# Turned 32x32 squares pass from SBUF to SBUF on GpSimd's queue, and the statistics move behind the twelfth chunk

### What does this kernel compute?

```python
def _graph_conv(feats, adj, W, b):
    agg = adj @ feats
    cat = jnp.concatenate([feats, agg], axis=-1)
    return jax.nn.relu(jnp.einsum('nd,df->nf', cat, W) + b)
h = _graph_conv(x, adj, W1, b1)
out = jax.nn.relu(_graph_conv(h, adj, W2, b2) + h)
...
x = _layernorm(x + out, axis=-1)
```

### What was edited?

The four transfers into DRAM and the gather are replaced by sixteen transfers from `squares` straight to `row_in`, issued by GpSimd as soon as the squares are turned. `squares` has another layout. `normalize` is cut in two: `statistics` behind the twelfth chunk, the rest behind the thirteenth; ScalarE's part moves from behind the thirteenth to behind the fifteenth. The rows of a block are stored one block later, behind the fifth chunk load, and the waits at the ends of blocks move to where the buffers are written. One more block is unrolled ahead of the loops of SyncE, ScalarE and VectorE, and GpSimd's loop is unrolled whole.

```diff
-    SPREAD_AT = 8
-    GATHER_AT = 12
-    NORM_READY_AT = 10
-    NORM_AT = 12
-    OUT_AT = CHUNKS - 1
+    SPREAD_AT = 7
+    STATS_AT = 11
+    SHIFT_AT = 12
+    NORM_AT = 14
+    OUT_AT = 4
...
-        squares = sb("squares", [P, HALVES, BLOCK])
+        squares = sb("squares", [P, TILES, HALVES, P])
...
-            def spread_squares(b):
-                sp.wait_ge(squares_ready, HALVES * (b + 1))
-                for i in range(P // QUAD):
-                    at = pre_norm[b].rearrange("(g r) (f i c) -> i r f g c", r=QUAD, f=HALVES, c=QUAD)
-                    sp.dma_start(at[i],
-                                 squares[i * QUAD:(i + 1) * QUAD].rearrange("r f (g c) -> r f g c", c=QUAD)
-                                 ).then_inc(spread_stored, 16)
-            def gather_rows(b):
-                sp.wait_ge(spread_stored, 16 * (P // QUAD) * (b + 1))
-                sp.dma_start(row_in[:], pre_norm[b].rearrange("(t p) d -> p t d", p=P)
-                             ).then_inc(row_landed, 16)
...
-                    if c == OUT_AT and layer == 1 and not first:
-                        store_rows(b - 1)
+                    if c == OUT_AT and layer == 1 and not first and not isinstance(b, int):
+                        store_rows(b - 2)
...
-            def normalize(b):
-                dve.wait_ge(row_landed, 16 * (b + 1))
+            def statistics(b):
+                dve.wait_ge(row_landed, 16 * MOVES * (b + 1))
...
+            def normalize(b):
                 dve.wait_ge(rstd_ready, b + 1)
...
-                    if layer == 1 and not first and c == NORM_READY_AT:
+                    if layer == 1 and not first and c == STATS_AT:
+                        statistics(b - 1)
+                    if layer == 1 and not first and c == SHIFT_AT:
                         normalize(b - 1)
...
-                if layer == 1 and not first:
-                    dve.wait_ge(spread_stored, 16 * (P // QUAD) * b)
-                    dve.wait_ge(out_stored[0], 16 * b)
...
+            def spread_squares(b):
+                pool.wait_ge(squares_ready, HALVES * (b + 1))
+                if b:
+                    pool.wait_ge(norm_ready[0], b)
+                    pool.wait_ge(norm_ready[1], b)
+                for i in range(P // QUAD):
+                    for q in range(P // QUAD):
+                        at = row_in[q * QUAD:(q + 1) * QUAD].rearrange("r t (f i c) -> r t f i c",
+                                                                       f=HALVES, c=QUAD)
+                        squared = squares[i * QUAD:(i + 1) * QUAD, :, :, q * QUAD:(q + 1) * QUAD]
+                        pool.dma_start(at[:, :, :, i, :], squared).then_inc(row_landed, 16)
...
+            for b in range(LAST):
+                spread_squares(b)
+                rstd_rows(b)
```

More of the change, by code:

```diff
@@ L14, with graph_resnorm_kernel @@
 EPS = 1e-5
-def graph_resnorm_kernel(nc, adj_t, x_t, x_rows, w1, w2, b1, b2, ident, h_t, pre_norm, out):
+def graph_resnorm_kernel(nc, adj_t, x_t, x_rows, w1, w2, b1, b2, ident, h_t, out):
     BLOCKS, CHUNKS = adj_t.shape[:2]
@@ L38, in graph_resnorm_kernel @@
     QUAD = 32
+    MOVES = (P // QUAD) ** 2
     TURN_AT = 1
-    SPREAD_AT = 8
-    GATHER_AT = 12
-    NORM_READY_AT = 10
-    NORM_AT = 12
-    OUT_AT = CHUNKS - 1
+    SPREAD_AT = 7
[3 more added lines that the diff above has]
+    OUT_AT = 4
     SELF_AT = 11
@@ L154, in graph_resnorm_kernel @@
         squares_ready = sem("squares_ready")
-        spread_stored = sem("spread_stored")
         row_landed = sem("row_landed")
@@ L299, in _ @@
             load_block(1, 0, first=True)
-            with sp.Fori(1, BLOCKS) as b:
+            load_block(1, 1)
+            with sp.Fori(2, BLOCKS) as b:
                 load_block(1, b)
+            store_rows(LAST - 1)
             for j in (0, PAIR):
@@ L394, in normalize @@
             def normalize(b):
+                if not isinstance(b, int):
+                    act.wait_ge(out_stored[1], 16 * b)
                 act.wait_ge(shift_ready, b + 1)
@@ L437, in act_t_free @@
                     act.wait_ge(h_stored, 16 * b)
-                if layer == 1 and not first:
-                    act.wait_ge(out_stored[1], 16 * b)
             for j in range(CK):
@@ L448, in _ @@
             split_block(1, 0, first=True)
-            with act.Fori(1, BLOCKS) as b:
+            split_block(1, 1)
+            with act.Fori(2, BLOCKS) as b:
                 split_block(1, b)
-            act.wait_ge(out_stored[0], 16 * LAST)
+            for pair in range(2):
+                act.wait_ge(out_stored[pair], 16 * LAST)
             act.wait_ge(shift_ready, LAST + 1)
@@ L541, in turn_squares @@
                     dve.wait_ge(resid_ready, HALVES * b + half + 1)
-                    nc.vector.transpose(squares[:, half, :],
-                                        act_t[:, half, :]).then_inc(squares_ready, 1)
+                    nc.vector.transpose(squares[:, :, half, :], act_t[:, half, :].rearrange(
+                        "p (t n) -> p t n", n=P)).then_inc(squares_ready, 1)
             def residual_piece(piece, half):
@@ L598, in normalize @@
                                                op0=ALU.mult, op1=ALU.mult).then_inc(shift_ready, 1)
+                if not isinstance(b, int):
+                    dve.wait_ge(out_stored[0], 16 * b)
                 for j in range(PAIR):
@@ L656, in _ @@
             split_block(1, 0, first=True)
-            with dve.Fori(1, BLOCKS) as b:
+            split_block(1, 1)
+            with dve.Fori(2, BLOCKS) as b:
                 split_block(1, b)
@@ L672, in _, with rstd_rows @@
         def _(pool):
-            nc.gpsimd.memset(minus_half[:], -0.5).then_inc(minus_half_ready, 1)
-            pool.wait_ge(minus_half_ready, 1)
-            with pool.Fori(0, LAST) as b:
+            def spread_squares(b):
[9 more added lines that the diff above has]
+                        pool.dma_start(at[:, :, :, i, :], squared).then_inc(row_landed, 16)
+            def rstd_rows(b):
                 pool.wait_ge(eps_ready, b + 1)
@@ L678, in _ @@
                                         op=ALU.pow).then_inc(rstd_ready, 1)
+            nc.gpsimd.memset(minus_half[:], -0.5).then_inc(minus_half_ready, 1)
+            pool.wait_ge(minus_half_ready, 1)
+            for b in range(LAST):
+                spread_squares(b)
+                rstd_rows(b)
+            pool.wait_ge(norm_ready[1], LAST)
             for piece in range(2):
@@ L885 @@
     h_t = nc.dram_tensor("h_t", arrays["x_t"].shape, F32).ap()
-    pre_norm = nc.dram_tensor("pre_norm", (blocks - 1, BLOCK, d), F32).ap()
     out = nc.dram_tensor("out", (blocks, 2, P, BLOCK // P // 2, d), F32, kind="ExternalOutput").ap()
-    graph_resnorm_kernel(nc, h_t=h_t, pre_norm=pre_norm, out=out, **ins)
+    graph_resnorm_kernel(nc, h_t=h_t, out=out, **ins)
     got = run_bass_kernel_spmd(nc, [arrays], core_ids=[0]).results[0]["out"]
```

### Where does the old version spend its time?

How to read it: one execution, slowest core, us unless ns; L and a number is a source line. 1 busy time by engine, 2 the same in 40 slices (tenths; PEclk the granted TensorE clock), 3 DMA queues, 4 the chain that set the end, 5 groups by cost and what they waited for, 6 DMA issues and landing times.

```text
span 801.7 us, 10358 instructions
## 1 busy us (share of the span) xinstructions
PE 792.4 (99%) x3591; PEld 658.3 (82%) x3591; DVE 425.7 (53%) x487; ACT 343.6 (43%) x365; POOL 8.8 (1%) x14
## 2 busy tenths in 40 slices
PE   9999999999999999999999999999999999999997
PEld 7888888888888888888888888887888888887876
DVE  6854444444454354544544556546565654656563
ACT  6744444444444444444435334343443434333441
POOL 0000000000000000000000000000000000000000
PEclk9999999999999999999999999999999999999999
DMA  9964655546546464464655667696876768687661
GB/s 334 390 234 160 214 176 176 195 157 209 184 156 211 157 209 157 168 224 159 207 171 211 208 169 260 253 287 235 257 262 181 260 248 284 235 262 258 180 248 47
DMA packets 82513, 172.29 MB, mean 215 GB/s; under 512 B 35008, under 2 KB 40256, under 8 KB 82496
## 3 DMA queue, kind: packets, MB, share of 16 engines
q1 hardware_dynamic: 81920, 171.53, 62.7%
q10 hardware_dynamic: 576, 0.52, 0.2%
HBM read 159.98 MB, written 12.06 MB: 215 GB/s over the span
## 4 chain that ended last, share of the span: by engine, by line
issue 97%; PE 2%; DVE 1%; POOL 0%; POOLq 0%; ACT 0%; DVEq 0%
PE acc L690 1%; PE acc L692 1%; PE acc L691 1%; POOL rstd L677 0%; DVE feat_lo L463 0%; DVE chunk_lo L463 0%; POOLq L58 0%; DVE stats L554 0%; POOL rstd L682 0%; ACT norm L385 0%; POOLq L675 0%; DVE act_t L526 0%; DVE last_stats L557 0%; DVE norm L600 0%; DVE var_eps L559 0%
## 5 line engine op out<-in xcount | busy, mean ns | idle before, releaser
L463 DVE TENSOR_TENSOR chunk_lo<-raw,chunk_hi 128x1024 fp32r<-128x1024 f32 (+1 forms) x260 | 312.0, 1207 | 288.5 <-ACT chunk_hi L315 287.0
L315 ACT ACTIVATE chunk_hi<-raw 128x1024 fp32r<-128x1024 f32 x252 | 267.1, 1060 | 394.2 <-PE acc L692 341.3
L690 PE MATMUL acc<-chunk_hi,z_hi 128*128 128x512 f32 (+1 forms) x520 | 201.3, 387 | 2.2 <-DVE chunk_lo L463 2.1
L691 PE MATMUL acc<-chunk_lo,z_hi 128*128 128x512 f32 (+1 forms) x520 | 200.7, 386 | 0.0
L692 PE MATMUL acc<-chunk_hi,z_lo 128*128 128x512 f32 (+1 forms) x520 | 200.6, 386 | 0.0
L690 PE MATMUL acc<-chunk_hi,x_hi 128*128 128x512 f32 x510 | 198.5, 389 | 0.0
L691 PE MATMUL acc<-chunk_lo,x_hi 128*128 128x512 f32 x510 | 198.5, 389 | 0.0
L692 PE MATMUL acc<-chunk_hi,x_lo 128*128 128x512 f32 x510 | 198.4, 389 | 0.0
L690 PEld LDWEIGHTS acc<-chunk_hi,z_hi 128*128 128x128 f32 x520 | 97.7, 188 | 23.9 <-DVE chunk_lo L463 4.5
L692 PEld LDWEIGHTS acc<-chunk_hi,z_lo 128*128 128x128 f32 x520 | 97.7, 188 | 19.6
L691 PEld LDWEIGHTS acc<-chunk_lo,z_hi 128*128 128x128 f32 x520 | 97.7, 188 | 19.6
(11 more groups left out here) (75 smaller groups left out, 363.9 us busy)
## 6 DMA issues: line engine op xcount, KB each, us to landing
raw<-adj_t SPq DMA_DIRECT2D x252, 512.0 KB, 3.4
feat_raw<-x_t SPq DMA_DIRECT2D x8, 512.0 KB, 4.7
h_t<-act_t SPq DMA_DIRECT2D x8, 512.0 KB, 3.7
feat_raw<-h_t SPq DMA_DIRECT2D x8, 512.0 KB, 5.6
res_h<-h_t SPq DMA_DIRECT2D x8, 512.0 KB, 4.9
res_x<-x_t SPq DMA_DIRECT2D x8, 512.0 KB, 5.7
pre_norm<-squares SPq DMA_DIRECT2D x28, 128.0 KB, 4.7
row_in<-pre_norm SPq DMA_DIRECT2D x7, 512.0 KB, 6.8
```

Of the source, the lines that this page charges most:

```text
L315: nc.scalar.activation(chunk_hi[c % RING][:], raw[c % RING][:], ACT.Copy).then_inc(hi_ready, 1)
L463: return nc.vector.tensor_tensor(out=out_lo, in0=src, in1=hi.bitcast(F32), op=ALU.subtract)
L690: nc.tensor.matmul(dst, sh, mh, start=start, stop=False, skip_group_check=resumed)
L691: nc.tensor.matmul(dst, sh, ml, start=False, stop=False, skip_group_check=resumed)
```

### What were the times without the change?

| what | value |
|---|---|
| median of three runs | 804.77 us (804.16 to 805.07) |
| profiled execution, time | 803.54 us |
| profiled execution, span | 801.7 us |
| PE busy | 792.4 us (99%) |
| DVE busy | 425.7 us (53%) |
| ACT busy | 343.6 us (43%) |
| POOL busy | 8.8 us (1%) |
| SyncE's DMA queue, share of 16 engines | 62.7% |
| `row_in<-pre_norm` x7, 512 KB each, issue to landing | 6.8 us |

### Faster or slower?

The kernel now needs 1.0% more time.

The kernel became slower: 813.75 us median (807.6 to 814.27, six runs) against 804.74 us (803.6 to 805.07, six runs) measured beside it. The recorded ratio, which is not that of the two medians (1.0112), is 1.0102, with a 95% interval of 1.0076 to 1.0128. One of the six runs took 807.6 us and the other five 811.7 to 814.3; why that one was quicker isn't shown. The profiled execution took 813.85 us, with a span of 812.0 us where the kernel before had 801.7.

The account below looks back on a forecast made before the run. TensorE was taken to set the pace in the second layer, idling only for late split chunks. Removing that gave 804.77 - 2.1 = 802.7 us, set to 802.4 because ordinary runs probably lose a little more; range 801.0 to 808.0.

Parts of the forecast that it names:

- sixteen transfers as one unbroken row: GpSimd's sixteen row transfers per block, priced like SyncE's at 0.64 us an issue and 4.7 us to landing, finish in time.
- The 25 us: Time from the end of the block's last turn to the moved statistics: about 25 us, 1.5 us a transfer.
- The ring of four chunks: Split chunks held ahead of TensorE in the second layer; said to forgive some 5 us more if rows come late.
- The way to the other side: GpSimd needs 2.2 us a transfer, seven blocks stall some 5 us each: about 837 us; slower by over 0.2%: 0.26.
- The gain of the second part: VectorE's normalization, cut into parts of about 3 and 1 us, is hidden by the ring, ending TensorE's 2.1 us idle.
- The 2.1 us: TensorE's idle time on late split chunks in the second layer, three times, longest 0.9 us; the change removes it.

### Why was the prediction wrong?

**The main cause.** The loss comes from GpSimd standing still behind every third of its sixteen transfers until that third one has landed. How many go out between two pauses is set by the size of GpSimd's store (`dynamic_dma_scratch_size`, 1024 in both kernels; the kernel before had no transfers on GpSimd's queue). In the changed kernel GpSimd paused five times a block, 131.9 us in all; the sixteenth transfer was issued about 29 us behind the turn of the squares in the blocks with the longest waits, VectorE waited 62.4 us for rows, and TensorE's weight loads 12.0 us for split chunks. With the store at 4096 and nothing else changed, one pause a block was left, both of these waits were gone, and the kernel took 799.56 us where the changed kernel had taken 813.75 and the kernel before, beside it, 803.35. With 2048 GpSimd paused behind every seventh, and the kernel took 799.58 us.

**The step that failed: sixteen transfers as one unbroken row.** The prediction gave them about 25 us, 1.5 us a transfer, before the statistics need the rows, took SyncE's price (0.64 us an issue, 4.7 us to landing), and concluded that they "would end well inside". The price of an issue was even right (0.58 us). What it left out is that GpSimd doesn't issue sixteen in a row. With three at a time, five landings of several microseconds stand between the issues, and those make up most of the 28.6 us from the first issue to the sixteenth in the first block: the pauses in the changed kernel's timeline are 4.60 + 5.92 + 3.36 + 3.37 + 2.45 = 19.7 us, and 8.9 us are left for fifteen issues. The rows were there 28.3 to 31.5 us behind the turn.

**Two terms beside it were mis-sized and nearly cancel.** The 25 us were 21.0: in the changed kernel VectorE asked for the rows 21.0 us behind the turn in every block. The 772.6 us from which the 25 were worked out are the start of the last of four statistics, and the first, 1.0 us earlier, had waited 1.6 us for its rows, which is 2.6 of the 4 us:

```profile
771.58 1.41 DVE L577 BATCH_NORM_STATS2 stats<-row_in 128x6 f32<-128x256 f32 x4 [1.61 <-DMA row_in<-pre_norm]
```

The ring of four chunks had been said to forgive some 5 us more, without a row for it; it forgave about 7.6. In the first block VectorE waited 10.1 us, and TensorE's matmuls, which otherwise start 0.23 us apart, show a gap of 2.5 us between two starts beyond that; a wait of 7.3 us in the fifth block cost nothing. Sixteen issues in one row (9.3 us) with the longest landing of the changed kernel behind them (7.3 us) would have fitted by either reckoning.

**The way to the other side was the right one, with the wrong mechanism and size.** It had GpSimd at 2.2 us a transfer, rows 35 us behind the turn, and a stall of some 5 us in each of seven blocks, 837 us in all. The rows came about 28 to 31 us behind it, for the pauses and not for a dear issue. The stall was mis-sized: VectorE's waits of 7.3 to 10.5 us a block came through to the weight loads with 12.0 us in all, 3.1 us at most.

**The gain of the second part was forecast, and too small.** That TensorE's waits would end with the normalization cut in two was right: with the old transfers and all the rest of the change the kernel took 800.01 us against 803.35. But that is 3.3 us, and with the larger store 3.8 us, where 2.1 us had been read. (Which part of that rest gains wasn't tried.) The 2.1 us was the row of TensorE's matmuls in the kernel before, three waits. The list of waits of that kernel has the weight loads in a row of their own:

```profile
PEld acc L690 <- DVE chunk_lo L463: 4.5, 6, 1.3
```

That is six late chunks and 4.5 us (total, times, longest). A matmul is shown busy for 0.39 us while the next starts 0.23 us behind it, so a gap of TensorE is shown some 0.16 us short, and a short one not at all. One of the gaps in the kernel before:

```profile
543.37 0.39 PE L692 MATMUL acc<-chunk_hi,z_lo 128*128 128x512 f32 x1
544.34 0.50 PE L690 MATMUL acc<-chunk_hi,z_hi 128*128 128x512 f32 x1 [0.59 <-DVE chunk_lo L463]
```

These two starts are 0.97 us apart, 0.74 more than 0.23, and the row counts 0.59. What was lost in all lies between the two rows: the starts of all late matmuls, taken against 0.227 us apart, give 3.5 us. The spans, 801.7 us before and 797.8 us with the larger store, are 3.9 us apart, of which 0.3 stood there before the first late chunk.

**What the sum of the slow kernel looks like.** From 797.8 us with the larger store to 812.0 us with the small one are 14.2 us. By the starts of the matmuls the gaps of the late chunks are 10.5 us of it (the weight loads' row, 12.0 us, is again a little too long), and 0.3 us stood there before the first gap. Most of the rest is the lower clock behind the first and the last gap, 3.1 us: between 505.66 and 508.99 us, most of it at a granted clock of 0.50, eight matmuls took 3.3 us that at 0.227 us each take 1.8, and behind the last gap matmuls again start 0.43 us apart, in a window (790 to 797 us) with a granted clock of 0.76. That part was read from the trace and not tried by itself.

**Two other causes that the runs exclude.** The DMA engines weren't too busy for the transfers: the same sixteen, beside the same chunk loads, landed in time with the larger store. How long a single pause lasts may still hang on them: the sixteenth transfer landed in 1.8 to 1.9 us in the changed kernel, where the chunk loads had nearly stopped (DMA share 0.08 to 0.26), and in 3.3 to 5.6 us with the larger store (0.74 to 0.95); that was not tried by itself. VectorE didn't hold up GpSimd: an issue took 584 ns at the least and in the median and 747 ns at the most, with 1024 as with 4096, and the pauses changed with the store alone. Whether some operation of VectorE can hold up an issue wasn't tried. The issues stayed cheap even in a row of fifteen (8.81 us in all, 0.59 each), and the cost lay elsewhere: in the pause behind every third transfer with 1024 and every fifteenth with 4096.

### What carries over to other kernels?

Before a group of transfers moves to GpSimd's queue, find out how many of them go out between two pauses. Here sixteen cost sixteen issues (9.3 us) and, one after the other, the landings behind which GpSimd paused: five with three at a time (26.1 to 29.1 us from the first issue to the sixteenth), one with fifteen (13.6 to 14.9 us); and the count ran on from group to group. Set the size for what the group needs and put the consumer far enough behind, or leave the transfers where they were: with the old five on SyncE's queue the rows landed in time, and the whole move to GpSimd's queue gained 0.45 us over that (799.56 against 800.01). And where TensorE sets the pace, read late operands from both rows: the matmuls' row showed too little here (2.1 us of about 3.5) and the weight loads' row too much (4.5).

### What did the runs show of the hardware?

In all three runs GpSimd went on only when the whole batch had landed: with 1024 the third transfer was issued at 472.5 us and landed 4.8 us later, at 477.4, and the next issue started at 477.73; with 2048 the seventh, issued at 474.4, landed 4.8 us later, at 479.2, and the next issue came at 479.57; with 4096 the fifteenth, issued at 479.1, landed 5.9 us later, at 485.0, and the last issue came at 485.48. The first transfer of each of these three batches had landed 2.4 to 2.6 us after its issue, and GpSimd didn't go on with that. From the last landing of a batch to the next issue it took 0.35 us at all 35 pauses with 1024, 0.39 to 0.40 at all 15 with 2048, and 0.49 at all 7 with 4096.

Nor did a long rest between blocks start the count anew. With 1024 the second block's first pause came behind two transfers, at 522.6 us, though the last of the block before had landed at 501.7; with 4096 the batches of the first pauses are 15, 14, 13, 12, 11, 10 and 9, block by block. The pauses come behind every third, seventh or fifteenth transfer of the whole run. So 4096, which takes fifteen, leaves a pause in every block of sixteen, and the rows were there only 1.5 to 2.7 us before VectorE asked for them.

Three, seven and fifteen are each one short of the size divided by 256 (4, 8 and 16). Why, no run shows, nor whether the size counts transfers, bytes or the 256 runs of 128 bytes of which the kernel makes up each transfer of 32 KB.

The median landing also rose with the length of the batch, from 3.2 us (three at a time) to 4.0 (seven) and 4.2 us (fifteen).
